# Batches of 160 keys instead of 256, weights loaded one stage earlier, and the key work of a sort moved ahead of and into a layer norm

**Profiler page.** One profiled execution on the slowest core, in us unless ns is written; L12 is line 12 of the kernel. 1 busy time (PEld: TensorE's weight loads), 2 busy tenths in 40 slices (PEclk: granted clock), 3 DMA queues, 4 the chain that ended last, 5 costly groups with the idle time before them and its releaser, 6 DMA issues. The chain is left out here.

```text
span 1011.7 us, 10924 instructions
## 1 busy us (share of the span) xinstructions
PE 466.5 (46%) x3581; PEld 362.9 (36%) x3581; DVE 607.8 (60%) x2312; ACT 214.7 (21%) x450; POOL 208.0 (21%) x214
## 2 busy tenths in 40 slices
PE   5955565664497664848998833200000016900000
PEld 5745565453271123636786821100000015700000
DVE  4996999386859875657776553942223101290487
ACT  2349863171203310112001012000000004200121
POOL 0000000000000000010000005777777720006504
PEclk9997878675678977789668555655555557855555
DMA  7000000010000000000000011010101240001002
GB/s 162 1 2 2 1 2 2 11 33 2 2 3 1 2 1 1 1 19 3 1 1 1 1 16 31 9 10 10 10 10 10 40 5 1 1 31 39 8 0 41
DMA packets 30787, 13.26 MB, mean 13 GB/s; under 512 B 25322, under 2 KB 30058, under 8 KB 30450
## 3 DMA queue, kind: packets, MB, share of 16 engines
q0 software_dynamic: 6144, 2.37, 3.6%
q1 hardware_dynamic: 21664, 9.04, 3.6%
q10 hardware_dynamic: 2904, 0.98, 0.6%
HBM read 8.48 MB, written 3.90 MB: 12 GB/s over the span
## 5 line engine op out<-in xcount | busy, mean ns | idle before, releaser
L1960 POOL DMA_INDIRECT gathered<-node_table,list_src_i x160 | 157.3, 983 | 50.5 <-issue 50.5
L2002 PE MATMUL bank<-e_w,e_hidden 128*128 128x64 f32 x256 | 37.2, 318 | 170.1 <-DVE expert_out L2320 168.9
L2002 PEld LDWEIGHTS bank<-e_w,e_hidden 128*128 128x128 f32 x256 | 36.5, 232 | 173.4 <-DVE expert_out L2320 169.1
L461 PE MATMUL bank<-dst_one_hot 128*128 128x128 bf16 x1024 | 71.9, 243 | 51.4 <-DVE dst_one_hot L529 30.2
L461 PEld LDWEIGHTS bank<-dst_one_hot 128*128 128x128 bf16 x1024 | 70.6, 111 | 53.0 <-DVE dst_one_hot L529 31.0
L2168 DVE SCALAR_TENSOR_TENSOR bank<-list_node_one_hot,node_rows_own,bank 128x192 f32<-128x192 bf16 x124 | 43.3, 419 | 63.4 <-remote 62.9
L529 DVE TENSOR_SCALAR dst_one_hot<-dst_hi 128x256 bf16<-128x256 bf16 x512 | 76.1, 369 | 8.6 <-PE bank L461 7.9
L404 ACT ACTIVATE dst_one_hot<-dst_lo,sign_edges 128x256 bf16<-128x256 bf16 x192 | 77.6, 510 | 15.5 <-PE bank L461 15.5
L2320 DVE TENSOR_TENSOR expert_out<-bank,e_b 128x512 f32<-128x512 f32 x16 | 11.0, 691 | 79.7 <-PE bank L2002 37.1
L1971 POOL DMA_INDIRECT node_rows<-segment_table,segment_end_i x32 | 31.1, 972 | 105.1 <-DMA segment_table<-segment_rows 95.7
L1989 PE MATMUL bank<-h_features,e_w 64*128 64x512 f32 x64 | 24.6, 820 | 52.7 <-ACT e_hidden L2022 34.9
(11 more groups left out here) (424 smaller groups left out, 1080.1 us busy)
## 6 DMA issues: line engine op xcount, KB each, us to landing
gathered<-node_table,list_src_i POOLq DMA_INDIRECT x160
segment_table<-segment_rows SPq DMA_DIRECT2D x3, 768.0 KB
dst_one_hot<-in_L_ffn_edge_index SPq DMA_DIRECT2D x2, 1024.0 KB, 7.4
out_dram<-edge_keys_then_tokens SPq DMA_DIRECT2D x4, 256.0 KB, 2.6
images<-in_x SPq DMA_DIRECT2D x2, 441.0 KB
images<-in_x ACTq DMA_DIRECT2D x2, 441.0 KB
e_w<-in_L_ffn_W SPq DMA_DIRECT2D x6, 128.0 KB
node_rows<-segment_table,segment_end_i POOLq DMA_INDIRECT x32
```

The costliest lines, as they stand in the source:

```text
L461: ins = pe.matmul(G.bank[0][:, 0:P], hot[u][:, b, 0:64, i:i + PAIR], hot[u][:, b, 64:P, i:i + PAIR], start=False, stop=True, skip_group_ch ...
L1960: pool.indirect_dma_start(Gt[:, j, :], None, A["table"], bass.IndirectOffsetOnAxis(ap=G.src_i[:, j:j + 1], axis=0)).then_inc(gat[g // per_ ...
L2002: ins = pe.matmul(G.bank[6 + n % 2][:, (u * EXP1 + e) * D:(u * EXP1 + e + 1) * D], HH[:, u, e, h * P:(h + 1) * P], W2[:, e, :], start=True ...
```

**Timings so far.**

| what | value |
|---|---|
| time, median of 3 runs | 1017.87 us (1013.95 to 1018.01) |
| time of the profiled execution | 1013.49 us |
| span of its profile | 1011.7 us |
| VectorE (DVE) busy | 607.8 us, 60% |
| TensorE matmul (PE) busy | 466.5 us, 46% |
| ScalarE (ACT) busy | 214.7 us, 21% |
| GpSimd (POOL) busy | 208.0 us, 21% |
| mean granted TensorE clock | 0.688 |

**Computes.**

```python
h = _L0_tok_ref(x, L0_tok_W, L0_tok_b)                    # image maps to 64 x 64 tokens of 64 features
h = _layernorm(h + _L0_attn_ref(h, Q, K, V), axis=-1)     # softmax over axis 1 of K x (Q x)^T
h = _layernorm(h + _L0_ffn_ref(h, ...), axis=-1)          # 8 experts, two layers with batch norm, dense mixture
h = _layernorm(h + _L1_attn_ref(h, E, Dx, Dy), axis=-1)
h = _layernorm(h + _L1_ffn_ref(h, ..., edge_index), axis=-1)

# in _L1_ffn_ref: a graph attention over 262144 random edges between 16384 nodes
src = jnp.concatenate([edge_index[0], loops])
dst = jnp.concatenate([edge_index[1], loops])
e = jax.nn.leaky_relu(a_src[src] + a_dst[dst], negative_slope=0.2)
e_max = jax.ops.segment_max(e, dst, num_segments=M)
ee = jnp.exp(e - e_max[dst])
denom = jax.ops.segment_sum(ee, dst, num_segments=M)
alpha = ee / (denom[dst] + 1e-16)
agg = jax.ops.segment_sum(h[src] * alpha[:, :, None], dst, num_segments=M)
```

**Change tried.**

- `SORTED` goes from 256 to 160: a batch holds ten rounds, and the branches for rounds 11 to 16 go away on VectorE and TensorE. More than 160 keys in a partition take a further full batch.
- In the first stage 28 columns instead of 24 are made as signs on ScalarE and 36 instead of 40 as one-hots on VectorE. The signs of steps 0 and 1 are issued ahead of embeddings 0 and 4; before, those of step 0 were issued ahead of embedding 4, and those of step 1 behind embedding 7.
- The weights of the first attention and of the first experts are loaded during the first stage. The column weights of the embedding share the images' buffer and are copied once half of the images have been used.
- In the second stage the constants of the experts come ahead of the scores' maxima and their folding ahead of the sort. ScalarE takes the batch norm's square roots as its first work of the stage.
- Six of the ten bin one-hots come ahead of the layer norm's sums, four between its sums and its scaling. TensorE counts all ten rounds ahead of the transposes of the tokens. Four look-ups stand between the steps of the gate, six in the first steps of the experts. The makes go one to a step from step 6 on, and nine of the ten sends into the steps of TensorE's loop.

```diff
-SIGNS = 24
+SIGNS = 28
 HOTS = 64 - SIGNS
 CAND = EW // SEG * 8 + 8
-SORTED = 256
-SHIFT = SORTED.bit_length() - 1
+SORTED = 160
 RB = SORTED // 16
+BATCHES = -(-EW // SORTED)
 EARLY_SORT = 14
-ALWAYS = 10
-ASKED = ((10,), (11, 12), (13, 14, 15))
-SENT = 16 * ALWAYS
+SENT = SORTED
...
+        assert 8 * NOP * D <= B // 2 * IMG
...
-        Wj = st.sb("col_weights", [IMG, 8 * NOP, D])
+        Wj = X[:, :, :].rearrange("h b w -> h (b w)")[:, 0:8 * NOP * D].rearrange("h (q d) -> h q d", d=D)
...
+                G.a0.load(A, sp)
+                G.e0.load(A, sp)
...
+                act.wait_ge(rows_mm, 2)
                 for k in range(4):
                     act.wait_ge(wj_mm, k + 1)
                     act.copy(Wj[:, 8 * k:8 * k + 8, :], G.bank[4 + k][0:IMG, :]).then_inc(wj_kept, 1)
...
                 for j in range(8):
-                    if j == 4:
-                        signs_of(0)
+                    if j % 4 == 0:
+                        signs_of(j // 4)
                     act.wait_ge(h_mm, j + 1)
                     act.activation(G.hT[:, :].rearrange("d (r j) -> d r j", j=8)[:, :, j],
                                    G.bank[1 + j % 7][:, 0:NTOK // 16], ACT.Identity, bias=bias[:, 0:1]
                                    ).then_inc(h_act, 1)
-                for q in range(1, NS):
+                for q in range(2, NS):
...
-                o.then(dve.tensor_scalar(r_i[:, :], r_i[:, :], SORTED - 16, None, ALU.add))
-                o.then(dve.tensor_scalar(G.batches[:, :], r_i[:, :], SHIFT, None, ALU.logical_shift_right))
-                o.then(dve.tensor_scalar(r_i[:, :], r_i[:, :], -SORTED, None, ALU.add))
-                o.then(dve.tensor_scalar(G.full_batches[:, :], r_i[:, :], SHIFT, None, ALU.logical_shift_right))
+                o.then(dve.tensor_copy(near_max[:, :], G.rounds[:, :]))
+                o.then(dve.tensor_scalar(near_max[:, :], near_max[:, :], 1.0 / RB, -1.0 / RB - 0.45, ALU.mult, ALU.add))
+                o.then(dve.tensor_copy(G.full_batches[:, :], near_max[:, :]))
+                o.then(dve.tensor_copy(near_max[:, :], G.full_batches[:, :]))
+                o.then(dve.tensor_scalar(near_max[:, :], near_max[:, :], 1.0, None, ALU.add))
+                o.then(dve.tensor_copy(G.batches[:, :], near_max[:, :]))
...
+class Attention0Weights:
+
+
+    def __init__(self, st):
+        self.Q, self.K = st.sb("q_w", [D, D]), st.sb("k_w", [D, D])
+        self.IV = st.sb("ident_v", [P, 2 * D])
+        self.other = st.sb("other_image", [P, P])
+        self.loaded = st.sem("attn0_params_in")
+
+    def load(self, A, sp):
+        sp.dma_start(self.Q[:, :], A["L0_attn_Q"]).then_inc(self.loaded, 16)
+        sp.dma_start(self.K[:, :], A["L0_attn_K"]).then_inc(self.loaded, 16)
+        for u in range(2):
+            sp.dma_start(self.IV[rows_of(u), 0:D], A["c_ident"][0:D, 0:D]).then_inc(self.loaded, 16)
+            sp.dma_start(self.IV[rows_of(u), D:2 * D], A["L0_attn_VT"]).then_inc(self.loaded, 16)
+        sp.dma_start(self.other[:, :], A["c_other"]).then_inc(self.loaded, 16)
...
-        LOOKED, MADE = ALWAYS, SENT // SEND
-        out_bank = (6, 7, 2, 3)
+        AHEAD, MADE = 4, SENT // SEND
+        out_bank = (6, 2, 3, 4)
...
-                sp.dma_start(Qw[:, :], A["L0_attn_Q"]).then_inc(par_in, 16)
-                sp.dma_start(Kw[:, :], A["L0_attn_K"]).then_inc(par_in, 16)
-                for u in range(2):
-                    sp.dma_start(IV[rows_of(u), 0:D], A["c_ident"][0:D, 0:D]).then_inc(par_in, 16)
-                    sp.dma_start(IV[rows_of(u), D:2 * D], A["L0_attn_VT"]).then_inc(par_in, 16)
-                sp.dma_start(other[:, :], A["c_other"]).then_inc(par_in, 16)
                 sp.dma_start(later_f[:, :], A["c_later"]).then_inc(c_in, 16)
-                w.load(A, sp)
                 sp.wait_ge(none_s, 1)
...
-                pe.wait_ge(ln0.x_ready, 2)
                 pe.wait_ge(tri_s, 2)
...
+                for j in range(RB):
+                    count_round(j, early)
+                add(zero, zero).then_inc(rank_mm, 1)
+
                 pe.wait_ge(folded, 1)
+                pe.wait_ge(ln0.x_ready, 1)
                 for q in range(NPAIR):
...
-                m, n = batch_rounds(G, pe)
-                for j in range(ALWAYS):
-                    count_round(j, early)
-                for js in ASKED:
-                    with pe.If(m - early * RB > js[0]):
-                        for j in js:
-                            count_round(j, early)
-                add(zero, zero).then_inc(rank_mm, 1)
-
...
-                    if n >= LOOKED + 4:
-                        send(n - LOOKED - 4)
+                    if n >= N + 2 - MADE:
+                        send(n - N - 2 + MADE)
                 out(NG - 1)
-                send(N - LOOKED - 3)
+                send(MADE - 1)
                 to_tokens(NG - 1)
-                for q in range(N - LOOKED - 2, MADE):
-                    send(q)
                 tf1.tensor(pe, G)
...
+                w.roots(act)
                 act.wait_ge(g_mm, 1)
                 act.copy(GT[:, :], G.bank[0][:, 0:D]).then_inc(g_kept, 1)
...
-                w.roots(act)
                 ln0.scalar(act, G.ln_eps[:, 0:1])
                 tf0.scalar(act, G)
...
-                def rounds_of(o, b, work):
-
-                    for j in range(ALWAYS):
-                        work(j)
-                    asked_rounds(o, b, work)
-
-                def asked_rounds(o, b, work):
-                    o.wait()
-                    dve.sem_inc(seen_dve, 1)
-                    for js in ASKED:
-                        at, j = o.n, js[0]
-                        with dve.If(m - b * RB > j):
-                            for i in js:
-                                work(i)
-                            o.wait()
-                            dve.sem_inc(seen_dve, 1)
-                        with dve.If(m - b * RB < j + 1):
-                            dve.wait_ge(o.sem, o.base + at)
-                            dve.sem_inc(o.sem, o.n - at)
-
-                def sort_batch(o, b):
-
-                    def sort_round(keys):
-                        def work(j):
-                            for h in range(2):
-                                top = sk[:, 16 * j + 8 * h:16 * j + 8 * h + 8]
-                                o.then(dve.max(top, keys))
-                                dve.sem_inc(seen_dve, 1)
-                                o.then(dve.match_replace(keys, top, keys, -1.0))
-                                dve.sem_inc(seen_dve, 1)
-                        return work
+                def sort_batch(o):
 
                     o.then(dve.memset(sk[:, :], -1.0))
                     dve.sem_inc(seen_dve, 1)
                     for is_wide, keys in ((0, cand), (1, both)):
                         at = o.n
                         with dve.If(wide > 0) if is_wide else dve.If(wide < 1):
-                            rounds_of(o, b, sort_round(keys))
+                            for j in range(2 * RB):
+                                top = sk[:, 8 * j:8 * j + 8]
+                                o.then(dve.max(top, keys))
+                                dve.sem_inc(seen_dve, 1)
+                                o.then(dve.match_replace(keys, top, keys, -1.0))
+                                dve.sem_inc(seen_dve, 1)
                         with dve.If(wide < 1) if is_wide else dve.If(wide > 0):
                             dve.wait_ge(o.sem, o.base + at)
...
-                def asked_one_hots(o, b):
-                    dve.sem_inc(seen_dve, 1)
-                    for js in ASKED:
-                        here = o.n
-                        with dve.If(m - b * RB > js[0]):
-                            for j in js:
-                                one_hots(o, j)
-                            dve.sem_inc(seen_dve, 1)
-                        with dve.If(m - b * RB < js[0] + 1):
-                            dve.wait_ge(own, o.base + here)
-                            dve.sem_inc(own, len(js))
-                            dve.sem_inc(hot_s, len(js))
-                    o.wait()
...
+                w.constants(dve)
                 for g in range(NG):
                     dve.wait_ge(s_mm, g + 1)
                     for i in range(GC):
...
                     dve.wait_ge(s_max, (g + 1) * GC)
                     dve.tensor_scalar(nmax[:, g * GC:(g + 1) * GC], rmax[:, g * GC:(g + 1) * GC], -1.0, None,
                                       ALU.mult).then_inc(s_neg, 1)
-                sort_batch(f0, 0)
-                w.constants(dve)
                 w.fold(dve, G.ident)
                 dve.sem_inc(folded, 1)
-
-                dve.wait_ge(s_exp, NC)
-                oa.then(dve.reciprocal(rinv[:, :], rsum[:, :]))
-                for k in range(4):
-                    c = slice(8 * k, 8 * k + 8)
-                    dve.wait_ge(ao_mm, k + 1)
```

(85 more changed lines are left out.)

**Outcome.** Faster: a run takes 4.0% less time than it did.

The changed kernel takes 976.27 us (median of 9 runs, 973.26 to 979.23), the kernel before 1016.66 us over the 10 runs made beside them. The ratio is 0.9604 with a 95% interval of 0.9584 to 0.9624: about 40 us, or 4%, faster. The prediction was 985 us, in a range of 970 to 1000.

The account below looks back on a forecast made before the run. Up to 445 us VectorE was taken to set the pace, except where it waits in turn for TensorE. The terms 12 - 1 + 4 + 18 = 33 us won gave 985 us, range 970 to 1000.

Parts of the forecast that it names:

- First stage: First stage: fewer one-hots save 4.7 us and earlier signs remove VectorE's 7.89 us wait for a count, together about 12 us.
- Start of the second stage: Second stage's start: early loads shorten a 6.04 us wait, but square roots ahead of ScalarE's first copy cost; 1 us lost.
- Constants in idle time and fewer branches: Second stage around the sort: constants fill idle time and branches behind the sort, part of a 4.43 us gap, shrink; 4 us won.
- Counts under the layer norm, and four look-ups in their place: Before the experts: counts run under the layer norm, four look-ups take the freed place, leaving six to the experts' steps.
- Experts' steps: Experts' steps, 135 us before: VectorE's makes from step 6 on lie over TensorE's sends; 117 us expected, 18 us won.
- 117 us, limited by TensorE: Experts' steps: expected length of 117 us instead of 135 us, with TensorE as the limit.
- I carry every microsecond to the end: Later stages: they keep their code, so every microsecond won before them was carried to the end.
- The strongest way to the other side: Signs and square roots put ScalarE on the path, 13 and 3 us; falling clock keeps experts at 135 us or more: 1025 us.

**Why the prediction was right, and where its sizes were off.**

The main cause of the measured gain is the place of makes and sends in the experts' steps. There VectorE makes operands (a make, about 4 us) into one of two buffers, and TensorE's send, 32 products, uses them and frees the buffer. In the kernel before, the send that a make needed stood two steps further on in TensorE's list, behind products that wait for VectorE's own gated results; so from the third make on the engines took turns. VectorE lost 27.8 us in five waits for a send, four of them 5.7 to 9.2 us long, and four makes stood behind the experts' steps with nothing of them to cover. In the changed kernel no make waits for a send, and these steps last 98.1 us instead of 137.2. With makes and sends alone put back, the changed kernel took 1000.7 us instead of 976.3, 24 of the 40 us won, and the experts' steps were 30.5 us longer; with the makes left in place and only the sends moved two steps on, it took 1025.7 us, with 53.7 us of waits in eight makes. The second run shows the mechanism by itself. The losses of the single edits do not add up to the gain: the counting put back (with the four look-ups behind it) costs 20.7 us and the old order of the signs 14.4 us, 59.5 us with the 24.4 us of the makes, because a part put back into the changed kernel does not give the stretch of before (with the counting back it is 66.6 us long, before it was 45.6). The shorter batch, the early loads and the place of the constants were not run alone.

Point by point:

- First stage, booked at 12 us for fewer one-hots and an earlier order of the signs, measured 13.2 us: right. 32 one-hots fewer took the low half from 47.2 to 42.7 us, and the wait of 7.89 us for a count vanished. With the old order of the signs alone a wait of 12.96 us came back at that place, and the kernel took 990.7 us.
- Start of the second stage, booked at 1 us lost because the square roots stand ahead of ScalarE's first copy: the mechanism was right, the size wrong. The last maximum ended 22.0 us into the stage before and its counterpart 26.4 us after, 4.5 us lost. The step that failed: of what holds VectorE's constant back, the prediction names only a load. The load came early, but the constant stood in VectorE's list behind a wait for GpSimd's iota, which ran 7.5 us into the stage; before, a DMA wait of 6.04 us had hidden all but 0.50 us of it, and the square roots came only after the sort. TensorE stood idle for 12.36 us behind its first product. With the square roots behind four copies the kernel took 969.7 us, 6.6 us less.
- Constants in idle time and fewer branches, booked at 4 us: right. From the sort to the bins 8.8 us went; 6.5 us of that had moved ahead, 2.1 us of the moved work (the constants) into idle time, and 2.3 us are less idle time: 4.4 us. The gap of 4.43 us behind the sort, which the prediction expected to shrink, is 4.59 us long after: the block for further batches now stands there too, and the gap of 2.39 us that was ahead of the bins went with it.
- Counts under the layer norm, and four look-ups in their place, booked at nothing: right in kind, the stretch grew by 2.4 us and took over 13.6 us of look-ups. With the counting put back behind the gate, and the four look-ups, which need it, in one piece behind it, the kernel took 997.0 us instead of 976.3, with a wait of VectorE of 14.6 us for the counts.
- Experts' steps, booked at 117 us and 18 us won, measured at 98.1 us and 39.1 us won: the mechanism (a make over a send) was right and the size too small by half. The step that failed is "117 us, limited by TensorE", for which the prediction gives no sum. TensorE was busy 81.3 of the 98.1 us after; VectorE, busy 90.6 of 98.1 us, is the one that is left as the limit. TensorE's busy time in these steps fell from 91.3 to 81.3 us, although before they held only nine of the ten sends (288 of 320 products), at a granted clock of 0.91 against 0.81 to 0.86. I had allowed for a lower clock; this stretch had the higher one.
- "I carry every microsecond to the end": wrong by 8.6 us. The second attention lost 6.0 us, the part up to it 1.2 us and the graph 1.4 us. Of the 6.0 us 4.5 are TensorE time: its products there were busy 127.5 us instead of 123.0 us at a mean granted clock of 0.67 instead of 0.69. A pause of 23 us ahead of the stage did not bring them back (169.4 us in the one execution of it), which speaks against the dense stretch just before as the cause. It stays open, also whether another execution of the same kernel would show the same length.
- The strongest way to the other side, 1025 us, asked for ScalarE on the path by its signs (13 us) and by the square roots (3 us) and for a falling clock in the experts. The signs stayed off the path: 28 of them took 11.3 us of each step of 14.3 us. The clock did not fall. The square roots did come onto the path, and took 4.5 us. The 1025 us are not added up from these terms either: without the 18 us won and with 13 and 3 us paid the sum is 1019 us.

The terms that were too small, 21 us in the experts and 1.6 us in two others, outweighed those that were too hopeful, 3.5 us at the start, 2.4 us from the bins to the first gated product and 8.6 us behind the change. This put the time 9 us below the forecast and inside the range. That it fell inside is in part luck: with the experts' term at its true size and the others as booked, the forecast would have been 964 us.

Two sections of the Trainium skill bear on this. "ScalarE: Activation LUTs", section "Table sets: the hidden batching unit", advises to do all the exps together and then all the square roots; the trace agrees: with the roots first, a table load of 1.28 us stands between ScalarE's copies and its first exponential, where the kernel before had none. The same load stands there with the square roots behind the four copies, which was the faster kernel, so it is not what cost the 6.6 us. "TensorE: Matmul & The Clock Gate", section "HAM oscillation — how this bites in real kernels", describes waits between groups of products that send TensorE back to its lower clock each time; the trace agrees in the experts' steps, since before, the steps with alternating makes and sends showed

```profile
380.00:390.00 10.00, 6.38 (x40) 4.35 (x40) 3.53 (x4) 0.00 (x0) 0.00 (x0) 0.66 0.01 2
```

and after, with the same kinds of products back to back,

```profile
340.00:350.00 10.00, 9.87 (x94) 6.66 (x92) 9.73 (x10) 2.89 (x4) 0.00 (x0) 1.00 0.01 2
```

Other rows of before do not fit it: TensorE was busy only 3.50 of 10 us in the first stage (50 to 60 us) at a granted clock of 1.00. That the waits set the clock in the experts' steps is thus not shown.

**What to carry to other kernels.**

When two engines hand each other a pair of buffers, look up where the release that a producer needs stands in the consumer's list: if work that waits for the producer stands ahead of it, the two take turns, and here moving the release by two steps cost 5 to 10 us a time. When all such waits are removed, take the floor of the stretch from the busy time of every engine, not from the one that looked slow while it was used in bursts. And before a work item is placed first in an engine's list, follow what it needs back through the lists of the other engines: here one constant of 0.06 us held TensorE for 12.36 us, and taking that wait away won 6.6 us, because VectorE's own list held the next step back too.

**What the runs showed of the hardware that was not expected.**

- In the late experts' steps the granted clock was 0.66 to 0.84 (a mix of the levels 1.2 and 2.4 GHz) where TensorE was busy 3.7 to 7.0 of 10 us (370 to 407 us before), and 1.00 (2.4 GHz) where it was busy 8.4 to 10 of 10 us in the changed kernel (338 to 378 us).
- In the second attention the clock also stood at 0.50 (1.2 GHz) in stretches in which TensorE was busy all of the time, in every kernel (before: 557 to 577 us, busy 10.00 of 10 us). The low level is thus not only the mark of an idle engine.
- The first iota of GpSimd in the second stage ran 6.9 us into it before the change, 7.5 us in the changed kernel and 8.8 to 9.7 us in the six edits of it, with nothing that the profile names ahead of it and no change in GpSimd's code. What it waits for is open; VectorE's constants, which wait for it, start no earlier.
